# Routing logits of a mixture-of-experts block: gate weights held and tokens moving, instead of tokens held and gate weights moving

## What was changed

The logits are computed with the 16 columns of `gate_parts` (8 experts, high and low) as the stationary operand and all 512 tokens moving, in four matmuls into `turn_bank` in place of sixteen into `logit_bank`. ScalarE copies the 16 x 512 result into a part of the tile `v`, which is not in use at that time. TensorE then turns it in four blocks of 128 tokens into `logit_bank`, ahead of the last pass of the next unit's a product, so that VectorE reads the logits in the same place and form as before.

```diff
+        logit_rows = v[0:2 * E, 0, :]
...
+        logit_rows_ps, logit_rows_ready = sem("logit_rows_ps"), sem("logit_rows_ready")
...
             gelu_a(0, 0, reused=False)
+            act.wait_ge(logit_rows_ps, 1)
+            copy(logit_rows, turn_bank[0:2 * E, :]).then_inc(logit_rows_ready, 1)
             ab_hi(1, 1, 1, reused=False)
...
                 pe.wait_ge(gate_hi_ready, 1)
                 pe.wait_ge(gate_lo_ready, 1)
+                for k, xx in enumerate((xn_hi, xn_lo)):
+                    for t in range(CT):
+                        last = mm(turn_bank[0:2 * E, :], gate_parts[:, t, :, :].rearrange("p k e -> p (k e)"),
+                                  tokens(xx)[:, t, :], start=(k == 0 and t == 0), stop=(k == 1 and t == CT - 1))
+                last.then_inc(logit_rows_ps, 1)
+
+            def turn_logits():
+
+                pe.wait_ge(ident_made, 1)
+                pe.wait_ge(logit_rows_ready, 1)
                 for tt in range(TT):
-                    for k, xx in enumerate((xn_hi, xn_lo)):
-                        for t in range(CT):
-                            last = mm(logit_bank[:, tt * 2 * E:(tt + 1) * 2 * E], tokens(xx)[:, t, tt * P:(tt + 1) * P],
-                                      gate_parts[:, t, :, :].rearrange("p k e -> p (k e)"),
-                                      start=(k == 0 and t == 0), stop=(k == 1 and t == CT - 1))
+                    last = nc.tensor.transpose(logit_bank[:, tt * 2 * E:(tt + 1) * 2 * E],
+                                               logit_rows[:, tt * P:(tt + 1) * P], ident[0:2 * E, 0:2 * E])
                 last.then_inc(logits_ps, 1)
...
             route_logits()
-            ab(0, 0, 1, reused=False)
+            ab_part(0, 0, 1, 0, before_last=turn_logits)
+            ab_part(0, 0, 1, 1)
```

## The computation

```python
logits = x @ gate_w.T                     # 512 tokens x 8 experts
probs = softmax(logits)
rw, sel = top_k(probs, 2)
rw = rw / sum(rw)
combine = sum(one_hot(sel, E) * rw[..., None], axis=1)
for e in range(E):
    h = gelu(x @ w1[e].T) * (x @ w3[e].T)
    out = out + combine[:, e:e + 1] * (h @ w2[e].T)
```

## Where the time went without the edit

| what | us |
|---|---|
| median of 3 runs | 104.74 |
| lowest, highest | 104.69, 104.93 |
| the profiled execution, its own time | 105.03 |
| the span of its profile | 103.3 |

### One profiled run, no edit

How to read it: one execution, slowest core, us unless ns; L and a number is a source line. 1 busy time by engine, 2 the same in 40 slices (tenths; PEclk the granted TensorE clock), 3 DMA queues, 4 the chain that set the end, 5 groups by cost and what they waited for, 6 DMA issues and landing times.

```text
span 103.3 us, 1726 instructions
## 1 busy us (share of the span) xinstructions
PE 97.7 (95%) x537; PEld 80.5 (78%) x537; DVE 73.7 (71%) x180; ACT 52.9 (51%) x113; POOL 55.3 (54%) x79
## 2 busy tenths in 40 slices
PE   5978999999999999999999999999999999999990
PEld 2236988788888888888878888899998788799770
DVE  1569477599676977966957735679788749898961
ACT  3358731555565275274274394933416565777520
POOL 6414795960383663763753859999322023388110
PEclk9999999999999999999999999999999999999999
DMA  2998000071996008107970000000000000000022
GB/s 52 320 355 362 31 0 0 6 283 44 247 382 271 0 3 269 45 0 264 431 320 0 0 0 0 0 6 0 0 0 0 0 0 3 6 0 0 0 102 102
DMA packets 3336, 10.09 MB, mean 98 GB/s; under 512 B 632, under 2 KB 1656, under 8 KB 3200
## 3 DMA queue, kind: packets, MB, share of 16 engines
q1 hardware_dynamic: 2752, 9.46, 25.6%
q10 hardware_dynamic: 576, 0.52, 1.5%
HBM read 9.45 MB, written 0.54 MB: 97 GB/s over the span
## 4 chain that ended last, share of the span: by engine, by line
PE 80%; DVE 8%; DMA 4%; issue 2%; POOL 2%; ACT 1%; ACTq 0%; DVEq 0%; POOLq 0%
PE bank L652 41%; PE bank L732 22%; PE bank L826 4%; DMA x_sb<-x 4%; PE bank L678 3%; PE bank L865 2%; PE bank L708 2%; PE bank L844 1%; DVE gates L1142 1%; PE bank L885 1%; DVE gates L1133 1%; ACT expo L566 1%; POOL gates L386 1%; PE bank L837 1%; PE bank L635 1%
## 5 line engine op out<-in xcount | busy, mean ns | idle before, releaser
L280 POOL TENSOR_TENSOR w_lo<-w_raw,w_hi 128x256 fp32r<-128x256 f32 (+1 forms) x31 | 33.3, 1085 | 22.4 <-ACT w_hi L421 18.7
L421 ACT ACTIVATE h_hi<-h 128x512 fp32r<-128x512 f32 (+1 forms) x18 | 10.5, 585 | 27.4 <-DVE h L1015 27.4
L652 PE MATMUL bank<-xn_hi,w_hi 128*128 128x512 f32 (+1 forms) x68 | 19.7, 370 | 0.0
L652 PE MATMUL bank<-xn_lo,w_hi 128*128 128x512 f32 (+1 forms) x68 | 19.6, 370 | 0.0
L652 PE MATMUL bank<-xn_hi,w_lo 128*128 128x512 f32 (+1 forms) x68 | 19.5, 368 | 0.0
L1015 DVE TENSOR_TENSOR h<-ungated,gates 128x512 f32<-128x512 f32 (+1 forms) x18 | 18.5, 1031 | 0.4
L931 DVE TENSOR_TENSOR h_lo<-h,h_hi 128x512 fp32r<-128x512 f32 (+1 forms) x16 | 11.1, 697 | 9.3 <-ACT h_hi L421 9.2
L421 ACT ACTIVATE w_hi<-w_raw 128x512 fp32r<-128x512 f32 (+1 forms) x32 | 15.6, 511 | 0.3 <-PE bank L732 0.3
L1006 DVE TENSOR_TENSOR ungated<-gelu,bank 128x512 f32<-128x512 f32 (+1 forms) x18 | 11.3, 626 | 5.8 <-ACT gelu L464 4.2
L652 PEld LDWEIGHTS bank<-xn_hi,w_lo 128*128 128x128 f32 x68 | 12.2, 188 | 2.4
L652 PEld LDWEIGHTS bank<-xn_lo,w_hi 128*128 128x128 f32 x68 | 12.1, 188 | 2.3
(11 more groups left out here) (140 smaller groups left out, 145.6 us busy)
## 6 DMA issues: line engine op xcount, KB each, us to landing
w_raw<-w_moe SPq DMA_DIRECT2D x7, 768.0 KB, 6.0
gates<-gate_rows SPq DMA_DIRECT2D x3, 512.0 KB, 5.2
wl_raw<-w_attn SPq DMA_DIRECT2D x1, 1024.0 KB, 8.0
w_raw<-w_moe SPq DMA_DIRECT2D x1, 512.0 KB, 5.0
x_sb<-x ACTq DMA_DIRECT2D x2, 128.0 KB, 3.3
x_sb<-x SPq DMA_DIRECT2D x2, 128.0 KB, 2.8
w_raw<-w_moe SPq DMA_DIRECT2D x1, 256.0 KB, 4.2
out<-expo SPq DMA_DIRECT2D x2, 128.0 KB, 1.7
```

The lines of the kernel that those rows point to most:

```text
L280: nc.gpsimd.tensor_tensor(out_, whole, hi.bitcast(F32), ALU.subtract).then_inc(s, 1)
L421: copy = lambda out_, in_, **k: nc.scalar.activation(out_, in_, ACT.Copy, **k)
L652: last = mm(ps[:, cols], w, xx, start=(k == 0 and t == 0), stop=(k == 2 and t == CT - 1))
```

## Timing with the edit

Slower: a run takes 1.1% more time than it did.

The kernel with the change takes 106.13 us (median of 4 runs, 105.47 to 106.81) against 104.84 us before on the same occasion: ratio 1.0109, 95% interval 1.0068 to 1.015. It is slower. In a later job the same kernel took 105.56 us (105.50 to 105.83) against 104.87 us, ratio 1.0079, interval 1.0052 to 1.0105. Two of the first four runs (106.60 and 106.81) stand about 1.1 us over the others, as single executions of the kernel before do (106.24 beside a median of 104.87), so I take the loss as about 0.8% and explain that; the ratios leave out executions more than 1.5% above the fastest of the same kernel.

The account below looks back on a forecast made before the run. TensorE was taken to bound the kernel: 1.70 us removed less 0.94 and 0.42 added saves 0.34, less a wait of 0.05 to 0.1 leaves about 0.26 us, so 104.48 us, range 104.2 to 104.85.

Parts of the forecast that it names:

- The sum in front: Logits on TensorE: sixteen matmuls (1.70 us) removed, four matmuls (0.94) and four turns (0.42) added, 0.34 us less.
- The step that failed: First unit to attention: TensorE's instructions stand one behind the other, so what is saved there should reach the end.
- The selection's delay: Logits and `combine` come about 0.65 us later; GpSimd's low parts start near 17.85 us instead of 17.17.
- the two margins that the forecast called narrow: Turn of `combine`, now at 18.50 us, and GpSimd's first low part, some 0.3 us before TensorE asks; both hold.
- the way to the slower side that it named: Copy or turns run 0.4 us longer, TensorE waits there, again at `combine` or GpSimd: 105.0 us; slower by over 0.2%: 0.14.

## Looking back

### Why the prediction was wrong

The change was forecast to save 0.26 us, 104.48 us with a range up to 104.85; it cost 0.7 us in one job (105.56 against 104.87) and 1.3 in the other (106.13 against 104.84, with two of four runs 1.1 us above the rest).

**The main cause.** The shorter logits let a GpSimd instruction start ahead of a VectorE multiply behind which it had started before, and the multiply then took 0.54 us longer. Per unit, TensorE makes an a and a b product from the tokens and later a y product from h; VectorE makes h by a multiply with the gates. As the logits became shorter, expert 0's y product ended earlier, ScalarE made the next high part of weights without its wait of 0.29 us, and GpSimd started the low part at 27.24 us, ahead of VectorE's multiply at 27.50; before it had been 27.55 against 27.40. The multiply took 1.23 instead of 0.69 us. From there the three engines go round in a ring, each releasing the next: ScalarE's high parts, GpSimd's low part, VectorE's multiply. The ring stayed 0.6 us late for the rest of the expert stage, and TensorE, which needs the PSUM banks that VectorE frees, stood 0.21 us at 68.5 and 0.61 us at 72.1.

Three changes show it. With GpSimd's piece held back behind the multiply and all else of the change kept, the kernel took 105.14 us against 105.56. With 0.65 us of useless matmuls added to the changed kernel, which restore that order, it took 105.16. With the multiply alone delayed in the kernel before, by 0.92 us, it took 105.64 against 104.87.

**The sum in front held.** Four matmuls and four turns in place of sixteen matmuls were to save 0.34 us on TensorE, less a wait of 0.05 to 0.1 for ScalarE's copy. The traces show four matmuls in 0.92 and four turns in 0.35 us (forecast 0.94 and 0.42), a wait of 0.09 us, and 0.32 us saved with the wait taken off (forecast 0.26).

**The step that failed** is the first one, that TensorE bounds the kernel without a break until the attention, "so what it saves here should reach the end". None of the 0.32 us reached the end, and TensorE lost 1.03 us at the ring's hand-overs (0.82 standing, 0.21 in three pairs of matmuls that ran slower). An engine without gaps can still have no room to move forward. Before the change, VectorE's product of gelu and b ended at 71.34 us and TensorE used the freed bank at 71.60; a wait of this kind ends 0.10 us after the product, so at most 0.16 us of any saving could have been used while the ring kept its place. That could be read from the trace of before. With GpSimd's piece held back behind the multiply, TensorE waited 0.33 us at this place and the kernel was not faster than before; the 0.16 us were gone too, since the ring itself was 0.16 us later by the later selection.

**The selection's delay was smaller than forecast, but it was not free.** `combine`, the gates of the two chosen experts, was to come 0.65 us later, and GpSimd's block of low parts with it. The logits were read 0.42 us later, yet GpSimd's block started at 17.25 instead of 17.17 us, which is 0.17 us later when each execution is counted from its first a product. Before, the subtraction of the two top logits took 0.50 us, ending with GpSimd's piece; after, it found GpSimd idle and took 0.17. So the two margins that the forecast called narrow (the turn of `combine` and GpSimd's first piece behind it) held, and the way to the slower side that it named, a stall at the new turns and again at the late `combine`, did not happen. But the block's later end passed to VectorE's multiply, as 0.19 of the 0.73 us by which the ring is late; the forecast gave this no cost. The larger part came by a way that was not named: GpSimd's next piece was released too early.

**The rule behind it.** The multiply and the subtraction read two SBUF tensors while GpSimd reads SBUF. The product of gelu and b has one input in PSUM; it took 0.69 us even at 45.98 us, in the middle of GpSimd's 45.49 to 47.78. The Trainium skill, in "SBUF — State Buffer", section "Who interferes with whom", states that a VectorE instruction with two SBUF inputs contends with a GpSimd instruction that reads SBUF, that one with at most one SBUF input does not, and that issue order decides who blocks; its section "SBUF: two separate sides" states that the one which starts first gets the shared port pair for its whole length. The traces agree: GpSimd's piece was stretched from 0.74 (its length in the run with the delayed multiply) to 1.15 us when it came second, the multiply from 0.69 to 1.23 when it did, and then it ended 0.55 us behind GpSimd's piece.

**What stays open.** With GpSimd's piece held back behind the multiply the kernel still measures 0.27 us over the kernel before (interval 0.11% to 0.46%). Its trace, counted from the first a product, shows 0.12 us of that: TensorE's lead of 0.35 us went into a wait of 0.33 and two pairs of matmuls that took 0.07 us longer each. The other 0.15 us is not shown; the profiled execution, of 104.92 us, is 0.22 us under its median. Why the pair behind such a wait is slower, and another one 2 us later, is open too. The group of runs near 106.7 us has no trace of its own.

### What to carry to other kernels

Before crediting a saving on the busiest engine, follow it to the last place where the other engines hand something back to it, and read the slack there: here it was 0.16 us, some 58 us after the saving. Then list what the earlier finish releases, and check whether any of it can overtake an instruction that shares a port with it: here GpSimd started 0.26 us ahead of the multiply instead of 0.15 behind, and undoing that gave back 0.42 us, more than the 0.32 that the change had saved. Where such a pair sits close, make the order a wait of its own before tuning anything in front of it.

### What the runs showed of the hardware

- A 128 x 512 fp32 multiply with two SBUF inputs that starts while a GpSimd tensor_tensor runs on SBUF ends 0.54 to 0.55 us after GpSimd's instruction, whatever its own start: 28.73 behind 28.18, 65.13 behind 64.58. The profile shows no wait for it, only a longer instruction.
- The ring of ScalarE, GpSimd and VectorE took 31.45 us for eight rounds in the kernel before, 31.43 in the changed one, 31.44 with GpSimd's piece held back and 31.45 with the multiply delayed, though it stood up to 1.1 us later against TensorE than before. It is 3.93 us a round, against 4.19 for TensorE's unit of a, b and y. With the useless matmuls in front, which put TensorE 0.29 us behind its place, it took 31.55.
- Four turns of 16 x 128 blocks took 0.35 us in a row (13.44 to 13.79 us), and TensorE's first pair of 256-column matmuls after a gap took 0.31 instead of 0.24 us.
